# Two expert stages with one layernorm pass, the affine part on the transposed rows, and keys spread by matmuls

**Trace summary.** One profiled execution on the slowest core, in us unless ns is written; L12 is line 12 of the kernel. 1 busy time (PEld: TensorE's weight loads), 2 busy tenths in 40 slices (PEclk: granted clock), 3 DMA queues, 4 the chain that ended last, 5 costly groups with the idle time before them and its releaser, 6 DMA issues. The chain is left out here.

```text
span 1797.8 us, 27846 instructions
## 1 busy us (share of the span) xinstructions
PE 1468.8 (82%) x7384; PEld 1028.8 (57%) x7384; DVE 1097.1 (61%) x3130; ACT 987.5 (55%) x2084; POOL 954.4 (53%) x949
## 2 busy tenths in 40 slices
PE   2166479994258395899999999999999999999976
PEld 2044348783135353567667667667676676676653
DVE  6685487867587277656545745655565565456237
ACT  0054215552054242576767767767677667677744
POOL 1023226673013233476767767767767767677844
PEclk9987779996565686999999999999999999999969
DMA  3312200001402201100100010010001001001000
GB/s 89 50 39 70 89 1 1 1 1 39 73 24 67 63 1 29 28 14 14 28 20 15 19 26 15 14 25 21 11 22 27 14 13 27 20 7 24 1 14 24
DMA packets 45025, 48.63 MB, mean 27 GB/s; under 512 B 7008, under 2 KB 31360, under 8 KB 44800
## 3 DMA queue, kind: packets, MB, share of 16 engines
q1 hardware_dynamic: 42880, 43.41, 10.1%
q0 software_dynamic: 2048, 4.20, 0.8%
HBM read 25.16 MB, written 5.51 MB: 17 GB/s over the span
## 5 line engine op out<-in xcount | busy, mean ns | idle before, releaser
L321 POOL TENSOR_TENSOR a_pl<-a_probs,a_ph 128x512 fp32r<-128x512 f32 (+3 forms) x640 | 707.5, 1123 | 325.7 <-ACT a_probs L444 309.3
L438 ACT ACTIVATE a_ph<-a_s 128x512 fp32r<-128x512 f32 (+3 forms) x640 | 343.2, 536 | 268.0 <-PE a_s L523 152.2
L597 DVE TENSOR_REDUCE a_part_max<-a_s 128x1 f32<-128x512 f32 (+2 forms) x628 | 363.1, 606 | 129.3 <-PE a_s L499 85.8
L444 ACT ACTIVATE a_probs<-a_s 128x512 f32<-128x512 f32 (+3 forms) x640 | 341.3, 533 | 0.0
L538 PE MATMUL a_o<-a_ph,a_vh 128*65 128x512 f32 (+3 forms) x640 | 259.7, 406 | 18.0 <-ACT a_ph L438 15.7
L499 PE MATMUL a_s<-a_k_lh,a_q_hh 128*128 128x512 f32 (+2 forms) x628 | 233.0, 415 | 9.4 <-DVE a_part_max L597 4.7
L522 PE MATMUL a_s<-a_q_hh,a_k_lh 128*128 128x512 f32 (+3 forms) x640 | 235.0, 367 | 2.3 <-DMA a_q_lm<-a_max_row 2.3
L523 PE MATMUL a_s<-a_q_lm,a_k_h 128*128 128x512 f32 (+3 forms) x640 | 236.7, 370 | 0.0
L545 PE MATMUL a_o<-a_pl,a_vh 128*65 128x512 f32 (+3 forms) x640 | 231.8, 362 | 0.8 <-POOL a_pl L321 0.7
L540 PE MATMUL a_o<-a_ph,a_vl 128*64 128x512 f32 (+3 forms) x640 | 230.7, 360 | 0.0
L522 PEld LDWEIGHTS a_s<-a_q_hh,a_k_lh 128*128 128x128 f32 x640 | 121.8, 190 | 48.6 <-issue 2.6
(11 more groups left out here) (430 smaller groups left out, 2634.4 us busy)
## 6 DMA issues: line engine op xcount, KB each, us to landing
a_k_h<-a_k_lh SPq DMA_DIRECT2D x64, 128.0 KB, 2.2
a_q_hh<-a_q_hh SPq DMA_DIRECT2D x64, 128.0 KB, 2.3
f0a_w<-w SPq DMA_DIRECT2D x16, 256.0 KB, 3.0
f0b_w<-w SPq DMA_DIRECT2D x16, 256.0 KB, 3.0
a_table<-rot_table SPq DMA_DIRECT2D x1, 2048.0 KB, 8.2
f0a_keys<-f0a_keys_dram SPq DMA_DIRECT2D x16, 112.0 KB, 6.4
f0b_keys<-f0b_keys_dram SPq DMA_DIRECT2D x16, 112.0 KB, 6.4
f0a_nrm_dram<-f0a_nrm SPq DMA_DIRECT2D x1, 1024.0 KB, 4.5
```

What stands on the lines that cost most here:

```text
L321: engine.tensor_tensor(pl[n % AHEAD][:, 0:width], probs[n % AHEAD][:, 0:width], ph[n % AHEAD][:, 0:width].bitcast(F32), ALU.subtract)\
L438: act.activation(ph[n % AHEAD][:, 0:width], s2[n % 2][:, 0:width], ACT.Exp, scale=SCALE).then_inc(ph_ready, 1)
L444: act.activation(probs[n % AHEAD][:, 0:width], s2[n % 2][:, 0:width], ACT.Exp, scale=SCALE).then_inc(exp_done, 1)
L597: dve.reduce_max(part_max[:, t, c:c + 1], bank[:, 0:width], AX.X).then_inc(max_done, 1)
```

**Timings so far.**

| | before |
|---|---|
| time, median of 3 runs | 1799.78 us (1798.38 to 1802.01) |
| profiled execution, its own time | 1799.51 us |
| profiled execution, span | 1797.8 us |
| busy TensorE / VectorE / ScalarE / GpSimd | 1468.8 / 1097.1 / 987.5 / 954.4 us |
| granted TensorE clock, whole span | 0.902 |
| 7.7 to 49 us: busy TensorE, VectorE, granted clock | 11.01 us, 31.21 us, 1.00 |
| 49 to 163 us: the same | 58.57 us, 90.12 us, 0.88 |
| 600 to 1798 us: the same | 1096.98 us, 681.78 us, 0.95 |

**Task.**

```python
x = x + 0.5 * ffn0(ln(x))      # ln: (x - mean) / sqrt(var + 1e-5), no gain
x = x + attn0(ln(x))
x = x + 0.5 * ffn0(ln(x))
x = x + 0.5 * ffn1(ln(x)); x = x + attn1(ln(x)); x = x + 0.5 * ffn1(ln(x))

def ffn0(x):                   # 8 experts, each takes 256 tokens
    norm = layer_norm(x, g, b)               # gain and shift
    scores = norm @ centroids.T
    for e in range(8):                       # in turn, from those left
        idx[e] = top_k(where(taken, -inf, scores[:, e]), 256)
    routed = x[idx]
    h = gelu(layer_norm(routed, g, b) @ w1 + b1) @ w2 + b2
    return (routed + h) put back in the tokens' order
```

**Change tried.**

- The load stage also builds the constants of the key search, once for both stages, and x is read in four pieces that the first stage waits for one by one.
- One set of statistics gives both layernorms: for the variance v of x, the twice normalised row has the root of v(1 + eps) + eps*eps. Gain and shift are columns now, applied by ScalarE as it copies the transposed rows out of PSUM, in the scoring and after each gather.
- The residual x + 0.5 ln(x) is made by ScalarE, 16 activations, in place of one pass of VectorE.
- The keys do not go to DRAM. A tile with each key repeated over 16 columns is made (VectorE for expert 0, ScalarE for the others) and a matmul with the identity spreads it over the partitions; ScalarE copies it out of PSUM. The matmuls of experts 1 to 7 stand behind count matmuls of the experts 0 to 2.
- The last expert's counting of places is split between ScalarE and VectorE.
- The closing read is four reads, each with its own addition.

```diff
-            sp.dma_start(sh.x[:], x_dram.rearrange("b (t p) d -> p (b t) d", p=P)).then_inc(x_loaded, 16)
-            sp.wait_ge(x_loaded, 16)
+            per = sh.tiles // X_PARTS
+            tiles = x_dram.rearrange("b (t p) d -> p (b t) d", p=P)
+            for i in range(X_PARTS):
+                sp.dma_start(sh.x[:, i * per:(i + 1) * per], tiles[:, i * per:(i + 1) * per])\
+                  .then_inc(sh.x_loaded[i], 16)
+        @block.vector
+        def _(dve):
...
+            dve.wait_ge(consts, 7)
+            made_shape(dve.tensor_copy(lane_all[:], lane[:]))
...
+            for s in range(SLOT_TILES):
+                made_shape(dve.tensor_scalar(sel.place[:, s:s + 1], lane_all[:], -1.0, -(s * P + 0.5), ALU.mult, ALU.add))
+                made_shape(dve.tensor_scalar(sel.slot[:, s:s + 1], lane_all[:], 1.0, s * P + 0.5, ALU.mult, ALU.add))
...
         def _(pool):
+            pool.iota(lane[:], pattern=[[0, 1]], base=0, channel_multiplier=1).then_inc(consts, 1)
...
+        half = sb("half", [P, E, 2, PAIR, G])
+        lanes = [sb(f"lanes{i}", [P, 2, PAIR, P]) for i in range(2)]
...
+        key_bank = [turn[1], hp[1]]
...
+        wide_half = lambda e: half[:, e].rearrange("p h j g -> p (h j g)").unsqueeze(2).broadcast_to(
+            [P, 2 * PAIR * G, RADIX])
+        USES_IN = {0: {0: 1, 2: 2, 5: 3}, 1: {0: 4, 2: 5}, 2: {0: 6, 2: 7}}
...
-            sp.dma_start(gain[:], g_dram.partition_broadcast(P)).then_inc(loaded, 16)
-            sp.dma_start(shift[:], b_dram.partition_broadcast(P)).then_inc(loaded, 16)
+            sp.dma_start(gain[:], g_dram).then_inc(loaded, 16)
+            sp.dma_start(shift[:], b_dram).then_inc(loaded, 16)
...
                     weights(e + 2, par)
             sp.wait_ge(y_stored, 16 * E * CT)
-            sp.dma_start(back[:], y_dram.rearrange("(t p) d -> p t d", p=P)).then_inc(y_back, 16)
+            tiles = y_dram.rearrange("(t p) d -> p t d", p=P)
+            for g in range(T // PER):
+                gs = slice(g * PER, (g + 1) * PER)
+                sp.dma_start(back[:, gs], tiles[:, gs]).then_inc(y_back[g], 16)
...
+            act.wait_ge(var_ready, 1)
+            act.activation(std[:], var[:], ACT.Sqrt).then_inc(std_ready, 1)
+            act.wait_ge(loaded, 48)
+            for g in range(T // PER):
+                act.wait_ge(nt_psum, g + 1)
+                act.activation(nt[:, g * BANK:(g + 1) * BANK], turn[g % 2][:], ACT.Identity, scale=gain[:, 0:1],
+                               bias=shift[:, 0:1]).then_inc(nt_ready, 1)
+            def keep_keys(e):
+                act.wait_ge(spread_key, e + 1)
+                if e == 0:
+                    act.wait_ge(chain, 1)
+                act.activation(keys[:, :, e, :], key_bank[e % 2][:].rearrange("p (h t) -> p h t", h=2), ACT.Copy)\
+                   .then_inc(keys_ready, 1)
+            def widen_keys(e):
+                if e >= 2:
+                    act.wait_ge(spread_key, e - 1)
+                act.activation(lanes[e % 2][:].rearrange("p h j (g r) -> p (h j g) r", r=RADIX), wide_half(e), ACT.Copy)\
+                   .then_inc(widened, 1)
+            act.wait_ge(widened, 1)
+            widen_keys(1)
+            keep_keys(0)
+            widen_keys(2)
...
+            def find_last():
+                act.wait_ge(token_ready, E - 1)
+                act.wait_ge(upto_ready, E)
+                act.activation(sign[0][:, 0:N // 2], upto[:, 0:N // 2], ACT.Sign, bias=place[:, 0:1],
+                               accum_out=half_balance[:, 0:1]).then_inc(last_signed, 1)
+                act.wait_ge(last_counted, 1)
+                act.activation(sign[0][:, N // 2:], upto[:, N // 2:], ACT.Sign, bias=place[:, 0:1],
+                               accum_out=half_balance[:, 1:2]).then_inc(last_signed, 1)
...
+            def keep_residual():
+                act.wait_ge(keep_ready, 2)
+                for t in range(T):
+                    mul = act.activation(sh.x[:, t, :], sh.x[:, t, :], ACT.Identity, scale=keep[:, t:t + 1],
+                                         bias=lift[:, t:t + 1])
+                mul.then_inc(kept, 1)
...
-                act.activation(routed_t[par][:], turn[0][:, 0:C], ACT.Copy).then_inc(rt_ready, 1)
+                act.activation(routed_t[par][:], turn[0][:, 0:C], ACT.Identity, scale=gain[:, 0:1], bias=shift[:, 0:1])\
+                   .then_inc(rt_ready, 1)
...
             def body(e, par):
+                if known(e):
+                    for use in USES_IN.get(e, {}).values():
+                        keep_keys(use)
+                        if use + 2 < E:
+                            widen_keys(use + 2)
+                if known(e) and e == 0:
+                    keep_residual()
                 if not known(e) or 3 <= e:
...
+                if g == 1:
+                    pe.wait_ge(loaded, 48)
                 if g >= 1:
                     pe.wait_ge(nt_ready, g)
                     for t in range(PER * (g - 1), PER * g):
                         mm = pe.matmul(counts[:, t * E:(t + 1) * E], nt[:, t * P:(t + 1) * P], cent[:],
                                        start=True, stop=True)
             mm.then_inc(scored, 1)
...
+            pe.wait_ge(nt_ready, T // PER)
+            def spread_keys(e):
+                pe.wait_ge(widened, e + 1)
+                if e >= 2:
+                    pe.wait_ge(keys_ready, e - 1)
+                    pe.wait_ge(chain, 1)
+                bank = key_bank[e % 2]
+                for h in range(2):
+                    for j in range(PAIR):
+                        mm = pe.matmul(bank[:, (h * PAIR + j) * P:(h * PAIR + j + 1) * P], lanes[e % 2][:, h, j, :],
+                                       sh.ident[:], start=True, stop=True)
...
             def count(e, r):
...
                     pe.wait_ge(cnt_ready, ROUNDS * e + r + 1)
                     pe.matmul(counts[:, 0:RADIX + 1], cnt[r % 2][:].broadcast_to([P, P]), pick[:], start=True, stop=True)\
                       .then_inc(counts_ready, 1)
+                    if known(e) and r in USES_IN.get(e, {}):
+                        spread_keys(USES_IN[e][r])
...
+            for t in range(T):
+                if first and t % (T // X_PARTS) == 0:
+                    dve.wait_ge(sh.x_loaded[t // (T // X_PARTS)], 16)
+                dve.bn_stats(stats[:, t, :], sh.x[:, t, :]).then_inc(stats_done, 1)
+            for t in range(T):
+                dve.wait_ge(stats_done, t + 1)
+                dve.bn_aggr(moments[:, t, :], stats[:, t, :]).then_inc(stats_done, 1)
+            dve.wait_ge(stats_done, 2 * T)
+            dve.tensor_scalar(var[:, 0, :], moments[:, :, 1], 1.0 + EPS, EPS * EPS, ALU.mult, ALU.add)
+            dve.tensor_scalar(var[:, 1, :], moments[:, :, 1], EPS, None, ALU.add).then_inc(var_ready, 1)
+            dve.wait_ge(std_ready, 1)
+            dve.reciprocal(rstd[:], std[:]).then_inc(rstd_ready, 1)
+            dve.wait_ge(rstd_ready, 1)
+            for t in range(T):
+                dve.tensor_scalar(nrm[:, t, :], sh.x[:, t, :], moments[:, t, 0:1], rstd[:, 0, t:t + 1],
+                                  ALU.subtract, ALU.mult).then_inc(nrm_ready, 1)
+            dve.tensor_scalar(keep[:], rstd[:, 1, :], 0.5, 1.0, ALU.mult, ALU.add).then_inc(keep_ready, 1)
+            dve.scalar_tensor_tensor(out=lift[:], in0=moments[:, :, 0], scalar=-0.5, in1=rstd[:, 1, :], op0=ALU.mult,
+                                     op1=ALU.mult).then_inc(keep_ready, 1)
             count = 0
...
+            for h in range(2):
+                dve.tensor_scalar(half[:, :, h].rearrange("p e j g -> p e g j"),
+                                  halves[:, h, :].rearrange("p (e g j) -> p e g j", e=E, j=PAIR),
+                                  1.0 / HALF if h else 1.0, None, ALU.mult).then_inc(key_ready, 1)
+            dve.wait_ge(key_ready, 2)
+            dve.tensor_copy(lanes[0][:].rearrange("p h j (g r) -> p (h j g) r", r=RADIX), wide_half(0))\
+               .then_inc(widened, 1)
...
                 for i in range(2):
                     if i:
+                        if known(e) and e <= 3:
+                            dve.wait_ge(keys_ready, E if e == 3 else e + 1)
...
                         if r == 4 and not (known(e) and e == E - 1):
+                            if known(e) and e <= 3:
+                                dve.wait_ge(keys_ready, min(e + 2, E))
                             if known(e) and e == 0:
-                                dve.wait_ge(key_loaded[1], 32 * G)
+                                dve.wait_ge(zeroed, 2)
...
-            dve.tensor_copy(high[:], key_of(0, 0)).then_inc(chain, 1)
+            dve.wait_ge(spread_key, 1)
+            dve.tensor_copy(high[:], key_bank[0][:, 0:GT]).then_inc(chain, 1)
...
             for part in range(3):
                 list_tokens(E - 1, part)
...
+            add_bias(E - 4)
+            dve.wait_ge(upto_ready, E)
```

(243 more changed lines are left out.)

20 lines of the change are left out of this document (6 added, 14 removed).

**Predicted.** A serial relay opens each balanced stage with nothing overlapping, so cuts there come off the end. Savings less the matmuls' loss: 30.9 us per stage, twice 61.8; 1799.8 - 61.8 + 0.8 (load) = 1738.8 us, range 1731 to 1750.

**After the run.** Faster: a run takes 2.9% less time than it did.

The changed kernel takes 1747.91 us (median of 4 runs, 1746.2 to 1748.48), the kernel before 1800.63 us in the same comparison: a ratio of 0.9707, 95% interval 0.969 to 0.9724, so 52.7 us less.

The account below looks back on a forecast made before the run.

Parts of the forecast that it names:

- Layernorm: Opening of each stage, first statistics to score copy: one pass in place of two, 17.0 us for 30.6, 13.6 saved.
- Keys: Each stage, score copy to first count: some 4.5 us in place of 11.0 through two DMA trips, 6.5 saved.
- The wait of 9.3 us for keys in expert 0: First expert of both stages: the 9.3 us wait for the other keys goes; ScalarE delivers them and should be ahead.
- The spreading matmuls: On TensorE in front of counts: 1.1 us each, priced at 1.5 us lost per stage.
- the split counting: Last expert of each stage: two counting passes, 2 x 1.97 us, halved between two engines, 1.4 us saved.
- the closing read in pieces: End of each stage: the last add is 0.6 us in place of 2.3 us of adds, 1.6 saved.
- The load stage: Constants, about 5.4 us on VectorE after 2 us on GpSimd, end the load stage perhaps 0.8 us later.
- A lower clock of TensorE in the last two thirds: 1097 us of work granted 0.89 in place of 0.95 would cost 74 us, giving 1813 us; slower had chance 0.02.

**Why the prediction was right, and its gain still too large.**

Forecast were 1739 us and a range of 1731 to 1750. Measured were 1747.91 us, faster, inside the range, but with a gain of 52.7 us in place of 61.

**The main cause.** Each balanced stage began with a relay in which the engines waited for one another and for DMA, and the change cut it. From the first statistics to the first count there were 41.6 us, now 22.1. Put back alone, the two-pass layernorm with its gain and shift on VectorE moved the scores from 17.04 back to 30.61 us in each stage, and the kernel took 23 us more (16 to 30). Put back alone, the trip of the keys through DRAM brought waits of 8.1 and 8.7 us on VectorE back in the first stage, and the kernel took 22 us more (15 to 29). By these times the two make 45 of the 52.7 us; by the traces of the stages they make 27.1 and 17.5, the same 45. The rest (the end of the stage, the residual on ScalarE, the load) no run puts back alone; it is read from the two traces.

**Layernorm, forecast 13.6 us a stage: held.** One pass takes 5.2 us to the reciprocals and 1.1 for four tiles; TensorE's own chain of transposes and scoring, 10.6 us before and after, was already the limit behind it. Measured 13.57.

**Keys, forecast 6.5 us less between the scores and the first count: 5.9 and 5.7.** In this part stands the first block, the four plain fp32 matmuls with the identity that spread one expert's keys. It was priced at 1.1 us, by the transposes in the trace of before. It took 2.04 us. (The constants that stood there before are 25 in the trace, not 28.)

**The wait of 9.3 us for keys in expert 0, forecast gone: gone.** The keys that ScalarE now delivers were in time, as forecast: VectorE no longer waits there.

**The step that failed: "The spreading matmuls (1.1 us each) ... which I price at 1.5 us lost."** These matmuls, four for the keys of each expert, stand in front of the count matmuls. Their cost was put at 1.5 us a stage and measured at about 5.3: expert 0 was 14.15 us long, for 11.66 before without its wait (20.92 less 9.26), and experts 1 and 2 were 13.68 each, for 12.25. A row of transposes was taken as the price of plain fp32 matmuls of the same shape. A plain one leaves two records for one of a transpose and takes twice as long. Between two counts VectorE needs about 1 us; a block of 1.1 us fits behind that, one of 2.04 does not. With the matmuls replaced by transposes and nothing else, expert 0 took 11.29 us and experts 1 and 2 12.25 each, and the kernel took 12.4 us less than the changed one (6 to 19). With each block's matmuls issued twice it took 15 us more (8 to 21), and where the granted clock was 0.50 each doubled block put its further 1.7 us in full in front of a count. The Trainium skill, "FP8 and Floating Point Precision", section "TensorE Precision Notes", says that true fp32 takes four passes through the array. The trace agrees: at 1.2 GHz the four further matmuls of a doubled block took 1.7 us (3.76 less 2.04), by an estimate of 516 cycles each or four for each of the 128 columns. The Trainium skill, "PSUM — Partial Sum Buffer", section "Engine vs sequencer instructions", says that matmuls start and complete in program order; the trace agrees: a count whose operand was there about 0.5 us after VectorE began it started only 1.44 us after, and ended at 34.94 us, behind the block's end at 34.92.

**The end of the stage, forecast 1.4 us for the split counting and 1.6 for the closing read in pieces: 2.4 together, otherwise made up.** From the issue of the closing read to the last add it took 6.5 us in place of 8.8, so 2.3. The split counting itself ran 2.85 us on ScalarE for 4.24, as forecast, but started 1.2 us later after the last `high`, behind the transposes of a gather that landed later, and gave 0.1 us. Why that gather landed later was not tried.

**The load stage, forecast 0.8 us later: 2.4.** The constants end at 9.19 us on VectorE. They begin there at 2.65 us, where the forecast had 2, and take 6.5 us, where it had 5.4: one of them took 1.10 us where its like takes 0.17 to 0.28. The 1.8 us of these two are about what was missing. Why that one was longer is open.

```profile
2.65 0.15 DVE L100 CAST load_lane_all<-load_lane 128x1 f32<-128x1 int32 x1 [2.65 <-POOL sel_pick_group L127]
...
4.05 1.10 DVE L110 TENSOR_SCALAR sel_weight<-load_iota_f 128x17 f32<-128x17 f32 x1
...
9.04 0.15 DVE L117 TENSOR_SCALAR sel_slot<-load_lane_all 128x1 f32<-128x1 f32 x1
```

**A lower clock of TensorE in the last two thirds, named as the strongest way to a slower kernel: did not happen.** From 600 us on the granted clock is 0.96 (0.95 before). The attention between the two stages was 1.9 us shorter, at a granted clock of 0.93 for 0.91; no run isolates that.

The gain was 8.3 us smaller than forecast. In both stages together the blocks in front of counts missed by 7.6 us, the part ahead of the first count by 1.4 and the end by 1.2, and the load missed by 1.6: 11.8 us. The other 3.5 us are small gains elsewhere, the attention's among them, which the sum did not have.

**What to carry to other kernels.**

Where every engine waits for the one before it, sum the relay from its rows; such a sum held to 0.1 us here for the part whose rows were of the same operations. Price an instruction by a row of the same kind, not only of the same shape: a transpose through TensorE and a plain fp32 matmul with the identity give the same tile, at 1.09 and 2.04 us for four at 1.2 GHz. Work put in the idle time of an engine that others wait for is free only up to the gap; measure the gap (1 us here), and cut the work to fit.

**What was not expected of the hardware.**

With the four spreading matmuls of each block issued twice, the longer blocks did not always cost time. With the clock at 2.4 GHz a block of eight took 2.02 us, against 3.76 us at 1.2 GHz a few microseconds later, and experts of 14.1 and 17.1 us stand side by side.

Early in the changed kernel the column of the granted clock reads 1.00, in this window as in those up to 75 us:

```profile
32.00:38.00 6.00, 4.27 (x20) 3.72 (x20) 3.04 (x20) 2.29 (x5) 0.00 (x0) 1.00 0.00 0
```

Yet the block at 32.87 us took 2.05 us for eight records, the pace of the lower level. The 1.00 that the kernel before shows from 7.7 to 49 us is no better borne out. Two transposes at 40.70 us took 0.69 us there, and in the changed kernel such a pair took 0.69 us at a granted 0.50 (155.42 us) and 0.44 at 1.00 (147.14 us). Durations of known instructions are the safer witness in these early stretches, and the mean clock of a span that holds one comes out too high.
